# A decoder layer on eight cores: gate weights from four DRAM copies, one softmax step moved behind another, new instruction orders

## The chip, the cores and the metric

The kernel runs on all 8 cores of one Trainium2 chip. Each core works on 8 of the 64 sequences with its own copy of all parameters, and the cores exchange nothing. The time is that of the slowest core, in device microseconds (us). Each core has TensorE (PE) for matrix products, VectorE (DVE), ScalarE (ACT) and GpSimd (POOL) for elementwise work, and SyncE (SP), which here issues most of the DMAs. The engines run side by side and wait for each other by semaphores.

## What is computed

Per sequence of 128 tokens with 128 features, three residual steps, each followed by a layer norm:

- x = norm(x + attention(x)). 16 heads of 8 features, softmax within chunks of 16 tokens, once over neighbouring tokens and once over tokens three apart, with the same projections; the two results are summed and projected.
- x = norm(x + cross(x, ctx)). One head against 77 context rows of 96 features, plain softmax.
- x = norm(x + sum over 8 experts e of c_e(x) * down_e(silu(gate_e(x)) * up_e(x))). Every expert works on every token, hidden width 512. The gate weight c_e is the product of two softmaxes over the experts (router, and gating with temperature 0.1), normalised over the experts.

All in float32; the big products are made of three float32r products of high and low parts.

## The kernel before

**Units, slots, steps.** A core's 8 sequences are 4 units of two sequences. A unit goes through the two attentions and the router; its expert work is done in slots. Slots 0 to 3 do experts 0 to 3 for unit 0 alone, slots 4 to 15 do one expert for two neighbouring units at once, slots 16 to 19 do four experts for unit 3 alone. A slot has two or four steps, 64 in all; a step is a `gate`, an `up` and a `down` on PE (three matmuls or six for each, lines 626 to 628), a `silu` and a `high` on ScalarE (lines 853, 859), an `h` on VectorE (line 1049) and a `low` on GpSimd (line 1168). At the end of a slot VectorE multiplies the slot's result by the gate weights (`y`, line 1068), and GpSimd adds it to the unit's sum (`add`). At the end of a unit PE transposes the sum (`yt`), VectorE adds the residual (`r3`), GpSimd and ScalarE normalise (`pow3`, `fin`), and SyncE stores (`store`, line 435).

**Orders.** Each engine's steps are written out in ORDER, one list for each engine, and each engine runs its list in that order and stands at a step until its semaphores are there. So a step that waits holds up everything behind it in its list. `fill` is two matmuls on zeros that keep PE at work; `piece` on ScalarE and `lo` on GpSimd split the expert weights into high and low parts.

**Self attention.** For unit u: `q`, `k`, `vs` project; GpSimd masks the queries by head (`qe0`, `qe1`); PE makes the scores of the unit's first and second sequence (`sc0`, `sc1`, the last block of both in `scl`, line 474); VectorE subtracts the maxima (`sm0`, `sm1`, `sml`), ScalarE takes exponentials (`e0`, `e1`, `el`). Then `rs` on VectorE sums the rows and takes reciprocals (lines 962, 963). The scaling by the reciprocals is split: VectorE does the first sequence (`nm0`, line 968), GpSimd the second (`nm1`, line 1153), both released by `rs`. VectorE transposes into the cleared tile `wide` (`pz` on GpSimd clears it; `tr0`, `tr1`, line 979), and PE multiplies with V (`av0`, `av1`, line 578). Links (`lk`) make VectorE wait for its own results; LINKS_UNIT is their number in a unit.

**V rows.** Of units 0 and 1, V is brought into the chunk layout by PE (`v0` to `v4`, VectorE masks by head at line 940). Of units 2 and 3 it goes through DRAM: SyncE stores it (`vo`), loads it back with 18 DMAs of 64 KB (`vi`, line 405), each of which reads 16 rows four times over (the outermost dimension of its source is a broadcast of 4), and ScalarE masks it by head (`vm`, line 769), which `av0` needs.

**Gate weights.** After `rt` and `cw` a unit's gate weights lie turned in SBUF (`cwT`). SyncE writes them to DRAM (`cs`, line 411: four DMAs of 16 rows with 32 tokens each) into `cwd`, 16 rows of 128 tokens for each unit. Each slot then needs the rows of its expert on all 128 partitions: `share` (line 430) reads them with one DMA whose source is broadcast 128 times, for one unit (128 KB) or two (256 KB), into one or two of the eight parts of `cwb`; the `y` of the slot waits for the part's count (16 for each DMA).

**SyncE's other steps.** `xl` loads a later unit's input and context when `kv` of the unit two before is done; `xr` loads its rows when the second variance of that unit is there.

Of the kernel before, what the change touches and what calls it, by code (L numbers as in the profile page):

```python
# [40 lines left out]
VROUND = 4  # L41
NVR = -(-NBLK * U // VROUND)
# [27 lines left out]
        "down gate up gate up gate down down down up gate down up gate up gate down up gate up down gate down down up "  # L70
        "gate yt up gate up down down gate up gate up down down gate up gate up down down down gate down up gate up "
        "gate up down gate up gate down up down gate up down gate up down down gate up yt gate up gate down up gate "
        "down up down down down down yb yt"
    ),
    "ACT": (
# [7 lines left out]
        "high high silu silu high silu ln2:3 high high silu th:3 high x2t:3 silu silu cw:3 silu high silu high high "
        "high silu silu high silu high silu fin high high silu silu high silu silu high high high silu silu high silu "
        "silu high high silu high high silu silu high silu high high silu silu high silu silu high high high silu "
        "silu high high silu silu high silu high silu high high silu high silu fin high fin fin"
# [1151 lines left out]
```

## Time and profile before

| | us |
|---|---|
| median of 3 runs | 229.17 (227.5 to 230.42) |
| the profiled execution's own time | 229.04 |
| its span on the slowest core (core 2), first to last instruction | 227.3 |
| spans of the eight cores | 221.8 to 227.3 |
| busy on core 2: PE, VectorE, ScalarE, GpSimd | 207.4, 139.8, 147.2, 177.4 |

The profile is one execution, recorded on every core. "Busy" of PE includes matmuls that overlap in its pipeline. The granted clock is the share of full speed (2.4 GHz) that TensorE was allowed in a stretch; 0.5 is its lower level, 1.2 GHz. An arrow `<-` behind an idle time names what ended it. All times below count from the core's first instruction. Everything ahead of about 52 us, the first silu, prepares units 0 and 1; from there on expert steps and the attentions of units 2 and 3 are mixed.

### The profile page before, as it was taken

The page shows a single profiled execution, that of the slowest core. Times are in us where ns is not written, and L with a number is a line of the kernel's source. Part 1 is how long each engine was busy: PE and PEld are TensorE (multiplying, and loading weights), DVE is VectorE, ACT ScalarE, POOL GpSimd, SP SyncE. Part 2 cuts the span into 40 slices and gives each one's busy share as a digit, 9 for nine tenths or more (in the row PEclk, how much of TensorE's full clock was granted, in tenths as well). Part 3 has the DMA queues.
Part 4 walks back from the last instruction along what each step waited for, and adds up shares of the span by engine and source line. Part 5 has one row for each costly group of instructions (what it writes and reads, how often), then busy time and mean ns, then how long its engine had stood idle before and what let it go on. Part 6 is the DMA issues. An engine that isn't in the chain of part 4 may idle for free.

```text
span 227.3 us, 4095 instructions; the slowest of 8 cores (221.8 to 227.3 us)
## 1 busy us (share of the span) xinstructions
PE 207.4 (91%) x1386; PEld 175.6 (77%) x1386; DVE 139.8 (62%) x339; ACT 147.2 (65%) x298; POOL 177.4 (78%) x163
## 2 busy tenths in 40 slices
PE   7887867979999999999599999999999999999991
PEld 5576756859898996878387888888787778899980
DVE  0489998645787876887275627575364474433632
ACT  2449454868876997965767696669566365464642
POOL 2699928989988979998955685977867698779791
PEclk9999999999999999999979999999999999999998
DMA  6999930101524013523400290000012510100001
GB/s 129 288 306 321 336 106 0 34 0 46 63 94 120 31 52 23 61 91 102 74 3 0 12 174 3 0 1 0 1 37 41 171 55 14 35 0 0 4 25 46
DMA packets 13205, 16.48 MB, mean 73 GB/s; under 512 B 1504, under 2 KB 11904, under 8 KB 13184
## 3 DMA queue, kind: packets, MB, share of 16 engines
q1 hardware_dynamic: 12512, 15.00, 26.5%
q10 hardware_dynamic: 528, 0.63, 1.1%
q0 software_dynamic: 144, 0.59, 0.9%
q8 instruction: 11, 0.18, 0.3%
q14 instruction: 10, 0.08, 0.1%
HBM read 15.36 MB, written 0.85 MB: 71 GB/s over the span
## 4 chain that ended last, share of the span: by engine, by line
PE 50%; DVE 16%; DMA 9%; SPq 7%; POOL 7%; ACT 6%; issue 4%; POOLq 0%; DVEq 0%; ACTq 0%
PE ring L626 8%; PE ring L628 8%; PE ring L627 8%; SPq L405 6%; PE y_ps L626 4%; PE y_ps L628 4%; PE y_ps L627 4%; POOL hL L1168 3%; DMA Vst<-vd 3%; DMA cwb<-cwd 3%; PE pair L578 3%; DVE wide L979 3%; POOL wide L1142 2%; DMA xT<-xT_in 2%; DVE keys L962 2%
## 5 line engine op out<-in xcount | busy, mean ns | idle before, releaser
L1168 POOL TENSOR_TENSOR hL<-sh,hH 128x512 fp32r<-128x512 f32 x64 | 82.1, 1299 | 21.3 <-ACT hH L859 20.9
L1049 DVE TENSOR_TENSOR sh<-sh,ring 128x512 f32<-128x512 f32 x64 | 43.7, 685 | 45.5 <-ACT sh L853 30.3
L626 PE MATMUL ring<-x2H,wH 128*128 128x512 f32 (+1 forms) x160 | 59.1, 369 | 2.9 <-ACT sh L853 2.6
L853 ACT ACTIVATE sh<-ring 128x512 f32<-128x512 f32 x64 | 38.0, 597 | 31.1 <-PE ring L628 17.7
L628 PE MATMUL ring<-x2H,wL 128*128 128x512 f32 (+1 forms) x160 | 56.3, 352 | 0.0
L627 PE MATMUL ring<-x2L,wH 128*128 128x512 f32 (+1 forms) x160 | 56.0, 350 | 0.0
L859 ACT CAST hH<-sh 128x512 fp32r<-128x512 f32 x64 | 37.9, 617 | 7.8 <-DVE sh L1049 7.4
L626 PEld LDWEIGHTS ring<-x2H,wH 128*128 128x128 f32 x160 | 30.4, 190 | 8.8 <-ACT sh L853 4.2
L628 PEld LDWEIGHTS ring<-x2H,wL 128*128 128x128 f32 x160 | 30.5, 190 | 4.0
L627 PEld LDWEIGHTS ring<-x2L,wH 128*128 128x128 f32 x160 | 30.6, 191 | 3.5
L1129 POOL TENSOR_TENSOR wL<-wraw,wH 128x512 fp32r<-128x512 f32 x24 | 30.2, 1280 | 0.0
L626 PE MATMUL y_ps<-hH,wH 128*128 128x512 f32 (+1 forms) x80 | 29.1, 363 | 0.7 <-DVE yexp L1068 0.5
L628 PE MATMUL y_ps<-hH,wL 128*128 128x512 f32 (+1 forms) x80 | 27.8, 347 | 0.0
L627 PE MATMUL y_ps<-hL,wH 128*128 128x512 f32 (+1 forms) x80 | 27.8, 347 | 0.0
L1142 POOL TENSOR_TENSOR wide<-score,pa 128x1152 f32<-128x1152 f32 x8 | 17.3, 2183 | 6.7 <-ACT score L744 6.7
L626 PEld LDWEIGHTS y_ps<-hH,wH 128*128 128x128 f32 x80 | 15.1, 189 | 4.4 <-issue 1.1
L1068 DVE TENSOR_TENSOR yexp<-y_ps,cwb 128x256 f32<-128x256 f32 (+1 forms) x19 | 10.4, 548 | 12.1 <-PE y_ps L628 8.8
L628 PEld LDWEIGHTS y_ps<-hH,wL 128*128 128x128 f32 x80 | 15.1, 189 | 2.0
L627 PEld LDWEIGHTS y_ps<-hL,wH 128*128 128x128 f32 x80 | 15.1, 189 | 1.4
L578 PE MATMUL pair<-wide,Vst 128*128 128x128 f32 x112 | 14.4, 280 | 0.9 <-DVE wide L979 0.9
L1119 POOL TENSOR_TENSOR rstd<-vareps,minus_half 128x2 f32<-128x2 f32 x12 | 8.4, 702 | 8.2 <-DVE vareps L910 7.9
L578 PEld LDWEIGHTS pair<-wide,Vst 128*128 128x128 f32 x112 | 13.2, 193 | 1.1 <-DVE wide L979 1.1
(148 smaller groups left out, 342.7 us busy)
## 6 DMA issues: line engine op xcount, KB each, us to landing
wraw<-weights SPq DMA_DIRECT2D x8, 768.0 KB, 18.0
cwb<-cwd SPq DMA_DIRECT2D x12, 256.0 KB, 6.9
Vst<-vd SPq DMA_DIRECT2D x36, 64.0 KB
cwb<-cwd SPq DMA_DIRECT2D x8, 128.0 KB, 5.1
selR<-sel POOLq DMA_DIRECT2D x1, 576.0 KB, 8.5
xrow<-x_in SPq DMA_DIRECT2D x4, 128.0 KB, 6.5
pb<-packB ACTq DMA_DIRECT2D x1, 392.0 KB, 6.0
xT<-xT_in SPq DMA_DIRECT2D x3, 128.0 KB, 5.0
```

The source lines that it names most:

```text
L405: sp.dma_start(Vst[k][rows_half(s), U * j:U * (j + 1), :].rearrange("p b d -> p (b d)"), src[s].unsqueeze(0).broadcast_to([QUAD, CHUNK, TO ...
L578: mm(dst, Vst[k][:, U * j + b, :], Pt[k][:, b, j].rearrange("p s x k -> p x s k"), start=j == 0, stop=False)
L626: mm(dst, wH[(slice(None), *w)][:, a:a + P], rh, start=start, stop=False)
L627: mm(dst, wH[(slice(None), *w)][:, a:a + P], rl, start=False, stop=False)
L628: return mm(dst, wL[(slice(None), *w)][:, a:a + P], rh, start=False, stop=stop)
L853: sc.activation(sh[:, n % 4, :], ring[2 * at % 3][:, :], ACT.Silu).then_inc(silu_ready, 1)
L859: sc.copy(hH[:, n % 4, :], sh[:, n % 4, :]).then_inc(hH_ready, 1)
L1049: ve.tensor_tensor(sh[:, at % 4, :], sh[:, at % 4, :], ring[(2 * at + 1) % 3][:, :], ALU.mult)\
L1068: ins = ve.tensor_tensor(dst, src[:, 0:width], cwb[:, pos:pos + width, :, :], ALU.mult)
L1129: po.tensor_tensor(wL[:, n // 3, n % 3, :], wraw[:, n // 3, n % 3, :], wH[:, n // 3, n % 3, :].bitcast(F32), ALU.subtract).then_inc(piece_ ...
L1142: po.tensor_tensor(Qbd[k][:, b], Qr[k][:, b].rearrange("p j (s k) -> p (j s) k", s=WIN) .unsqueeze(2).broadcast_to([P, n, QUAD, CHUNK]), h ...
L1168: po.tensor_tensor(hL[:, n % 4, :], sh[:, n % 4, :], hH[:, n % 4, :].bitcast(F32), ALU.subtract)\
```

## The change

Three things change. `cwd` gets four copies: each `cs` DMA writes its rows four times, and each `share` issues one DMA per unit, whose source has the copy as its outermost dimension and each copy's rows 32 times; the count that `y` waits for becomes the number of such DMAs. `nm1` on GpSimd no longer waits for `rs` but for the end of `nm0`; `nm0` loses its link, and `tr0` waits for it instead. And all five orders are replaced by others that hold the same steps; "found with scatter in all times" says that the search for them varied the durations it assumed.

Of the orders, the parts that the prediction speaks of are shown.

```diff
+COPIES = 4
...
     "PE": (
-        "fill fill fill fill q:0 k:0 fill vs:0 q:1 sc0:0 sc1:0 scl:0 k:1 vs:1 v0:0 v1:0 v2:0 v3:0 sc0:1 sc1:1 v4:0 "
-        "scl:1 fill fill kv:0 av0:0 av1:0 wo:0 fill fill v0:1 v1:1 v2:1 v3:1 x1t:0 v4:1 qx:0 kv:1 sx:0 av0:1 pt:0 "
-        "ax:0 av1:1 fill fill fill fill x2t:0 wo:1 rt:0 q:2 k:2 gate up vs:2 gate up gate x1t:1 up gate qx:1 up sx:1 "
...
+        "q:0 k:0 fill fill fill vs:0 q:1 sc0:0 sc1:0 scl:0 v0:0 v1:0 k:1 fill fill v2:0 v3:0 sc0:1 vs:1 sc1:1 fill "
+        "v4:0 kv:0 scl:1 av0:0 av1:0 fill v0:1 fill wo:0 v1:1 fill fill v2:1 v3:1 x1t:0 v4:1 qx:0 kv:1 sx:0 av0:1 "
+        "pt:0 ax:0 av1:1 wo:1 x2t:0 fill fill fill rt:0 q:2 k:2 gate up vs:2 gate up gate x1t:1 up gate qx:1 up sx:1 "
...
     "ACT": (
...
-        "ln2:0 th:0 x2t:0 piece cw:0 q:2 silu vh:2 ln1:1 silu silu high x1t:1 qx:1 silu ex:1 kv:2 high high high e0:2 "
...
-        "pt:2 high silu piece piece high silu high high silu vm:3 silu ln2:2 silu silu high th:2 x2t:2 high high high "
...
+        "x2t:0 piece piece piece cw:0 q:2 silu ln1:1 silu vh:2 x1t:1 silu qx:1 silu ex:1 kv:2 high high high high "
...
+        "el:3 silu silu silu high high silu high pt:2 high silu high vm:3 high silu silu ln2:2 high th:2 oc0:3 high "
...
     "DVE": (
-        "k:0 vl:0 sm0:0 sm1:0 sml:0 v0:0 v1:0 rs:0 nm0:0 v2:0 v3:0 sm0:1 v4:0 tr0:0 tr1:0 sm1:1 sml:1 vl:1 rs:1 nm0:1 "
...
-        "sm1:2 sml:2 ax:1 y h rs:2 tl:1 nm0:2 rt:1 h h y h k:3 tr0:2 tr1:2 cw:1 y h oc1:2 wo:2 h h y sm0:3 sx:2 h "
...
+        "k:0 vl:0 sm0:0 sm1:0 sml:0 v0:0 v1:0 rs:0 v2:0 nm0:0 sm0:1 v3:0 tr0:0 v4:0 tr1:0 sm1:1 sml:1 vl:1 rs:1 nm0:1 "
...
+        "sm1:2 sml:2 ax:1 y h rs:2 tl:1 nm0:2 h h rt:1 y h k:3 tr0:2 y tr1:2 cw:1 h oc1:2 wo:2 h h sm0:3 y sx:2 h "
...
     "POOL": (
-        "qe0:0 qe1:0 qe0:1 qe1:1 pz:0 nm1:0 xb:0 lo:0 lo:1 lo:2 lo:3 pz:1 nm1:1 pow1:0 xb:1 lo:4 x1b:0 lo:5 lo:6 lo:7 "
...
+        "qe0:0 qe1:0 qe0:1 pz:0 qe1:1 nm1:0 lo:0 lo:1 lo:2 lo:3 xb:0 pz:1 nm1:1 pow1:0 xb:1 lo:4 lo:5 lo:6 lo:7 x1b:0 "
...
     "SP": (
-        "xl:0 xl:1 cs:0 vo:2 xr:0 share share vi:2 share share vo:3 xr:1 cs:1 share vi:3 share share cs:2 share share "
-        "share share store share cs:3 share share share share share share share share store store store"
+        "xl:1 xr:0 xl:0 cs:0 vo:2 share share vi:2 share cs:1 share vo:3 share xr:1 vi:3 share share share cs:2 share "
+        "share share share cs:3 store share share share share share share share share store store store"
...
-LINKS_UNIT, LINKS_FFN = 21, 3
+LINKS_UNIT, LINKS_FFN = 20, 3
...
-        cwd = nc.dram_tensor("cwd", [UNITS, E * U, P], F32, kind="Internal").ap()
+        cwd = nc.dram_tensor("cwd", [COPIES, UNITS, E * U, P], F32, kind="Internal").ap()
...
-        def cwb_uses(t):
-
-            return sum(cwb_at_slot(v) == cwb_at_slot(t) for v in range(t + 1))
+        def cwb_parts(t):
+
+            return sum(len(SLOTS[v][0]) for v in range(t + 1) if cwb_at_slot(v) == cwb_at_slot(t))
...
-                        sp.dma_start(cwd[u, :, BLK * i:BLK * (i + 1)], cwT[k][BLK * i:BLK * i + E * U, :])\
+                        sp.dma_start(cwd[:, u, :, BLK * i:BLK * (i + 1)].rearrange("r e t -> e r t"),
+                                     cwT[k][BLK * i:BLK * i + E * U, :].unsqueeze(1).broadcast_to([E * U, COPIES, BLK]))\
...
-                    sp.dma_start(cwb[:, at:at + len(us), :, :].rearrange("p s b t -> p s (b t)"),
-                                 cwd[us[0]:us[-1] + 1, U * e:U * (e + 1), :].rearrange("s b t -> s (b t)").unsqueeze(0)
-                                 .broadcast_to([P, len(us), TOKU])).then_inc(cwb_in[at], 16)
+                    for i, v in enumerate(us):
+                        sp.dma_start(cwb[:, at + i, :, :].rearrange("p b t -> p (b t)"),
+                                     cwd[:, v, U * e:U * (e + 1), :].rearrange("r b t -> r (b t)").unsqueeze(1)
+                                     .broadcast_to([COPIES, P // COPIES, TOKU])).then_inc(cwb_in[at], 16)
...
-                    dve.sem_inc(prec_ready[k], 1)
...
-                    lk(ve.tensor_tensor(v, v, prec[k][:, 0:NBLK * NQ].unsqueeze(2).broadcast_to([P, NBLK * NQ, CHUNK]),
-                                        ALU.mult))
+                    ve.tensor_tensor(v, v, prec[k][:, 0:NBLK * NQ].unsqueeze(2).broadcast_to([P, NBLK * NQ, CHUNK]),
+                                     ALU.mult).then_inc(n0_done[k], 1)
...
                     if b == 0:
                         dve.wait_ge(pz_ready[k], g + 1)
+                        dve.wait_ge(n0_done[k], g + 1)
...
-                    dve.wait_ge(cwb_in[pos], 16 * cwb_uses(n))
+                    dve.wait_ge(cwb_in[pos], 16 * cwb_parts(n))
...
                 elif name == "nm1":
-                    pool.wait_ge(prec_ready[k], g + 1)
+                    pool.wait_ge(n0_done[k], g + 1)
```

## Rows read from the trace of the kernel before

**Rows 1.** Spans of three of the eight cores.

```profile
core 2: 227.3 us, clock 0.988
...
core 4: 225.4 us, clock 0.989
...
core 6: 221.8 us, clock 0.995
```

**Rows 2.** Busy time by stretch: expert phase of cores 2 and 6.

```profile
core 2: us, PE busy (x) PEld busy (x) DVE busy (x) ACT busy (x) POOL busy (x), PEclk, DMA share, GB/s
...
53.00:216.00 163.00, 159.39 (x985) 135.25 (x985) 100.13 (x237) 112.83 (x214) 132.46 (x119) 0.99 0.22 46
...
53.00:211.00 158.00, 157.34 (x986) 134.03 (x985) 99.23 (x238) 112.52 (x213) 132.16 (x118) 1.00 0.17 47
```

**Rows 3.** PE, cores 2 and 4 (start us, us, instruction, idle before): the gap.

```profile
112.00 0.50 PE L626 MATMUL ring<-x2H,wH 128*128 128x512 f32 x1 [2.56 <-ACT sh L853]
...
111.98 0.50 PE L626 MATMUL ring<-x2H,wH 128*128 128x512 f32 x1 [2.39 <-ACT sh L853]
```

**Rows 4.** Busy time by stretch, core 2: behind that gap.

```profile
112.60:116.00 3.40, 3.40 (x11) 2.59 (x10) 3.34 (x6) 1.71 (x4) 1.71 (x3) 0.50 0.02 5
```

**Rows 5.** ScalarE in order of time, core 2, around that gap.

```profile
105.24 0.59 ACT L853 ACTIVATE sh<-ring 128x512 f32<-128x512 f32 x1
...
108.70 2.77 ACT L769 ACTIVATE Vst<-Vst,pa 128x576 f32<-128x576 f32 x4 [2.87 <-DMA Vst<-vd]
```

**Rows 6.** What ended ScalarE's waits at line 769, core 6.

```profile
  DMA Vst<-vd: 0.5, 1
```

**Rows 7.** SyncE's DMA issues in order of time, core 2.

```profile
82.15 1.71 SPq L411 DMA_DIRECT2D cwd<-cwT  x4
...
85.95 0.38 SPq L430 DMA_DIRECT2D cwb<-cwd  x1
...
86.44 15.85 SPq L405 DMA_DIRECT2D Vst<-vd  x18
```

**Rows 8.** Busy time by stretch, core 2: three stretches of DMA.

```profile
87.00:94.00 7.00, 6.78 (x92) 5.40 (x91) 4.86 (x11) 5.56 (x11) 6.71 (x8) 1.00 0.60 35
...
95.00:103.00 8.00, 7.67 (x35) 5.95 (x34) 6.67 (x11) 5.88 (x11) 7.82 (x8) 1.00 0.28 92
...
133.00:136.00 3.00, 3.00 (x15) 2.32 (x14) 1.01 (x3) 2.94 (x4) 2.95 (x3) 1.00 0.99 272
```

**Rows 9.** VectorE in order of time, core 2: nm0, units 0 to 2.

```profile
18.93 1.77 DVE L968 TENSOR_TENSOR score<-score,keys 128x576 f32<-128x576 f32 x1
...
31.22 1.78 DVE L968 TENSOR_TENSOR score<-score,keys 128x576 f32<-128x576 f32 x1
...
70.02 0.79 DVE L968 TENSOR_TENSOR score<-score,keys 128x576 f32<-128x576 f32 x1
```

**Rows 10.** GpSimd in order of time, core 2: nm1 of unit 1.

```profile
31.21 1.17 POOL L1153 TENSOR_TENSOR score<-score,keys 128x576 f32<-128x576 f32 x1 [3.02 <-DVEq L964]
```

**Rows 11.** VectorE in order of time, core 2: slot 11's y.

```profile
173.89 0.69 DVE L1068 TENSOR_TENSOR yexp<-y_ps,cwb 128x512 f32<-128x512 f32 x1 [0.36 <-DMA cwb<-cwd]
```

**Rows 12.** PE in order of time, core 2: first projections, scores.

```profile
5.08 1.30 PE L500 MATMUL pair<-xT,pa 128*128 128x288 f32 x2 [0.30 <-DMA xT<-xT_in]
...
12.21 1.74 PE L474 MATMUL ring<-keys,wide 128*64 128x64 f32 x40 [0.75 <-POOL wide L1142]
```

**Rows 13.** PE in order of time, core 6: first projection.

```profile
4.92 0.72 PE L500 MATMUL pair<-xT,pa 128*128 128x288 f32 x2
```

**Rows 14.** ScalarE in order of time, core 2: ahead of first silu.

```profile
48.52 0.62 ACT L845 CAST wH<-wraw 128x512 fp32r<-128x512 f32 x1
...
49.99 0.22 ACT L839 ACTIVATE lg<-lg 128x16 f32<-128x16 f32 x1 [0.84 <-DVE lg L1019]
```

**Rows 15.** VectorE in order of time, core 2: unit 0's second variance.

```profile
44.33 0.17 DVE L910 TENSOR_SCALAR vareps<-mv 128x2 f32<-128x2 f32 x1
```

**Rows 16.** DMA issues, core 2, 35 to 60 us: unit 3's input.

```profile
xT<-xT_in SPq DMA_DIRECT2D x1, 128.0 KB, 2.1
```

More of the change, by code:

```diff
@@ L70 @@
[L70 to L73, printed above, removed]
[1 row of a table added]
+        "pt:2 gate up gate down down down down up gate up gate up gate up down down gate up ax:2 gate up down gate "
@@ new lines @@
+        "down av0:3 av1:3 x2t:2 up gate down up wo:3 rt:2 down gate up down gate down up gate up x1t:3 down qx:3 gate "
+        "up gate sx:3 up down pt:3 down gate down up gate ax:3 up down gate down up gate up gate down up down gate up "
+        "yt x2t:3 gate down down up gate up down gate up gate down up gate down down up rt:3 gate down up gate down "
+        "up gate up down gate up gate up down down gate up down gate up gate up down down gate down up gate up down "
+        "gate up gate yt up gate down down down up gate up down gate up down gate up gate down up gate down down up "
@@ L74 @@
+        "gate up down down gate up gate up down down gate up gate up gate down down up yt gate up gate down up down "
+        "gate up down down down down yb yt"
     ),
     "ACT": (
[4 rows of a table removed]
-        "oc0:2 piece piece piece silu high silu ln1:2 x1t:2 high qx:2 silu ex:2 high high e0:3 e1:3 el:3 silu silu "
-        "pt:2 high silu piece piece high silu high high silu vm:3 silu ln2:2 silu silu high th:2 x2t:2 high high high "
-        "oc0:3 cw:2 silu ln1:3 silu high silu silu x1t:3 high high high qx:3 silu ex:3 silu silu high pt:3 silu high "
@@ L83 @@
[L83 to L86, printed above, removed]
+        "q:0 vh:0 q:1 e0:0 e1:0 el:0 k:1 piece vh:1 piece piece piece e0:1 piece kv:0 piece e1:1 el:1 oc0:0 oc1:0 "
@@ new lines @@
+        "piece piece piece piece ln1:0 x1t:0 piece qx:0 ex:0 piece kv:1 pt:0 piece piece piece oc0:1 oc1:1 ln2:0 th:0 "
+        "x2t:0 piece piece piece cw:0 q:2 silu ln1:1 silu vh:2 x1t:1 silu qx:1 silu ex:1 kv:2 high high high high "
+        "pt:1 e0:2 e1:2 el:2 silu ln2:1 th:1 high x2t:1 silu silu q:3 high high silu cw:1 vm:2 silu vh:3 silu high "
+        "piece high kv:3 oc0:2 piece piece piece piece ln1:2 silu x1t:2 high qx:2 silu ex:2 piece high high e0:3 e1:3 "
+        "el:3 silu silu silu high high silu high pt:2 silu high silu vm:3 high silu silu ln2:2 high th:2 oc0:3 high "
@@ new lines @@
+        "x2t:2 silu cw:2 high high silu silu high ln1:3 x1t:3 silu high qx:3 silu high ex:3 silu high pt:3 silu high "
+        "high silu silu high high silu high silu ln2:3 high silu th:3 x2t:3 silu high silu silu high high high fin "
+        "silu silu high cw:3 silu high high silu silu high high silu silu high high silu silu high high silu high "
+        "silu silu high silu high high silu silu high high silu silu high silu fin high silu high high silu silu high "
+        "high silu silu high high silu silu high high silu silu high high silu high silu high fin fin"
@@ L87 @@
     ),
     "DVE": (
[1 row of a table removed]
[1 row of a table added]
         "wo:0 v0:1 v1:1 v2:1 v3:1 v4:1 tr0:1 sx:0 pt:0 tr1:1 ax:0 tl:0 wo:1 rt:0 cw:0 h h k:2 h sx:1 pt:1 h sm0:2 "
[4 rows of a table removed]
[4 rows of a table added]
     ),
     "POOL": (
[3 rows of a table removed]
-        "add add xb:3 low low low low pow2:2 add lo:21 nm1:3 lo:22 lo:23 low low low low pow1:3 x1b:3 add low low low "
-        "low add low low low low pow2:3 add low low low low add pow3 add low low low low low low low low low add add "
-        "low low low add low low pow3 low low low low low low add low low low add low low low add low low low add low "
@@ L103 @@
-        "low add low add pow3 pow3"
[3 rows of a table added]
+        "lo:21 low low low low nm1:3 lo:22 x1b:2 add xb:3 pow2:2 low add lo:23 low low low low pow1:3 low low x1b:3 "
+        "low add low low low pow2:3 low low add low low pow3 low add low low low low add low add low low low low low "
+        "low low add low add low low pow3 low low low low add low low low add low low low low add low add low low low "
+        "add low low add pow3 pow3"
     ),
     "SP": (
-        "xl:0 xl:1 cs:0 vo:2 xr:0 share share vi:2 share share vo:3 xr:1 cs:1 share vi:3 share share cs:2 share share "
```

6 lines of the change are left out of this document (1 added, 5 removed), and 15 rows, old and new, of the table ORDER.

## The prediction

> **What bounds the kernel now.** I read the spans of the cores first, then PE's busy time in the expert phase, then the idle time in front of single instructions. The cores do the same work, yet their spans run from 221.8 to 227.3 us [rows 1], and the slowest sets the time. From the first expert to the last PE's matmuls follow each other, 157.34 of 158 us on core 6 and 159.39 of 163 on core 2 [rows 2], so a core is fast or slow by what interrupts PE. On core 2 one interruption stands out: 2.56 us idle at 112.00, ended by ScalarE's silu [rows 3], and behind it a stretch at half the granted clock, the 1.2 GHz level, 3.4 us long [rows 4], which costs half of that, 1.7 us. Core 6 has neither, and is 5.5 us shorter.
>
> The silu was late because ScalarE, which works in order, stood 2.87 us at `vm:3` (the mask on unit 3's V rows) for the DMA that brings those rows [rows 5]; core 6 stood there 0.5 us [rows 6]. SyncE's queue says why. The 18 loads (`vi:3`) are issued from 86.44, but a gate-weight broadcast (`share`, slot 4) lies right ahead of them [rows 7], and while it runs, from 87 to 94, the DMA engines are 60% busy and move 35 GB/s; the V loads behind it move 92 GB/s at a DMA share of 0.28, and broadcasts of the same shape reach 272 GB/s at another time [rows 8]. So 256 KB took 7 us, and 18 x 64 KB at 92 GB/s another 12.8, to 106.8; the mask began at 108.70, 1.9 us after that.
>
> Before the first expert the bound is VectorE's chain of softmax steps. There `nm0`, the scaling of batch 0, takes 1.77 and 1.78 us for units 0 and 1, and 0.79 for unit 2 [rows 9]. In the two long cases GpSimd's `nm1` starts in the same moment, having waited for VectorE's reciprocal [rows 10].
>
> **Part 1, `nm1` behind `nm0`.** The two no longer run together, so `nm0` should take its lone 0.79: 2 x 0.98 = 2.0 us off the chain. Against this, `nm1` ends later, but `tr1`, which needs it, stands behind other VectorE steps, and GpSimd idled 3.02 us ahead of `nm1:1` [rows 10]. The dropped link costs nothing: `tr0` now waits for the same result. Bounds: 0 (if the length had another cause) to -2.0; I take -2.0, since only the shared start sets the cases apart.
>
> **Part 2, the broadcast from four copies.** Writing the copies makes the `cs` rows four times as many, of 128 bytes; their four issues, now 1.71 us in all [rows 7], remain four. Each `share` reads one unit, so the 12 double ones become 24 DMAs: 12 more issues of 0.4 us [rows 7] on a queue that waits most of the time. The outermost dimension of the source is now 4, as it is in the V loads. Those move 92 GB/s on a DMA share that is 4.5 of 16 engines [rows 8], and I take the same for the new broadcasts: 128 KB in 1.4 us, a double slot in 2.85 instead of 7. Bounds: 16 engines at 272 GB/s (1.0 us) and the old 7 us. With 1.0 the V rows would land 1.9 us sooner still, ahead of need, so the sum would be the same. The Trainium skill (DMA: Bandwidth & Descriptors, Why a DMA increments its semaphore by 16 and not by 1) says that the number of engines is the largest up to 16 that divides the slowest dimensions of both sides; this speaks against the change, by 16 to 4 engines, and the V loads' share agrees with it.
>
> SyncE's order changes too. Ahead of `vi:3` stand the same steps as before, but `share` 3, `vo:3` and `xr:1` now come between `cs:1` and it. On VectorE a `y` step now precedes `cw:1`, at most 0.7 us [rows 11]. So `cs:1` is issued by 84.6 (82.15 + 1.71 + 0.7), is landed 2.1 us later as now (85.95 against 83.86), at 86.7; two broadcasts (0.8), `xr:1` (0.4), and `vi:3` is issued from 87.9 instead of 86.44. The broadcasts' data run from 88.1 (1.5 after issue, as now) to 91.0, the V loads for 12.8 us to 103.8, landed at 105.7 by the same 1.9. ScalarE was free at 105.83 [rows 5], and in the new order it does one more silu first. So the wait goes; I leave 0.3 us of PE idle time, bounds 0 and 2.56. That is -2.25 us, and on core 2 -1.7 more, as the half-clock stretch followed that idle time. Next late is `share` 5, behind the V loads: another 2.85 us, landed near 109, about when slot 5's sum needs it; this is rival C.
>
> **Part 3, the orders.** All orders hold the same steps. Where they change I cost four things. PE starts without warm-up fills: its first projection ran at the low level on core 2 even after eight fill matmuls, 1.30 us for two, against 0.72 on core 6 [rows 12, 13]. Now all cores start cold, and the fills stand behind it. The scores of batch 1 wait for GpSimd's masks, not for PE (0.75 us idle at 12.21 [rows 12]), which covers part. If the clock stays low until the scores, they start up to 2 us late; nearest is core 2 itself: +0.3 for it, +0.9 for cores that now start warm; bounds 0 and 2. Next, two more weight pieces of 0.62 us ahead of ScalarE's `cw:0`, where it idled 0.84 [rows 14]: +0.4, bounds 0 and 1.2. Third, unit 2's input load moves behind `xr:0`, so behind the variance at 44.33 [rows 15]; unit 3's landed in 2.1 us [rows 16], while PE wants it after `rt:0`, which follows a copy that ScalarE ends just past 48.52 [rows 14]: 4.2 us of cover, no cost; without it q:2 and all gates behind it would slip. Fourth, `store` 0 goes behind `cs:3`, so `share` 11 no longer queues behind an output that waits for normalisation; VectorE's 0.36 us wait [rows 11] goes: -0.2. For the rest of the shuffle no row gives a price. Outside the stall PE idles 0.7 to 1.1 us in the whole expert phase [rows 2], so a gain is at most 1; a loss can be a stall like today's, 2.6 + 1.7. I take 0, nearest to most of the trace, and keep the ends.
>
> **Sum.** Core 2: 227.3 - 2.0 + 0.3 + 0.4 - 2.25 - 1.7 - 0.2 = 221.85. Core 4, where the stall is 2.39 us [rows 3] and which is counted here without a half-clock stretch behind it: 225.4 - 2.0 + 0.9 + 0.4 - 2.1 = 222.6. The slowest should be near 222.5. The profiled execution took 229.04, 1.7 more than its span and within 0.1% of the median of 229.17, so 222.5 + 1.7 = 224.2 us, 2.2% below the median.
>
> **Rivals.** A is this forecast, range 222 to 225.5. B: the cold start eats what part 1 gives. For it: nothing warms PE before 5 us. Against: core 2 starts cold now and loses under 1 us to core 6. B is its upper bound, 2 us where A takes 0.9: 224.2 + 1.1 = 225.3. C: the stall stays or moves, to slot 5's sum behind `share` 5, or to a spot that the new order makes; with 2.3 us idle and the clock's 1.7 on one core at least: 224.2 + 4.0 = 228.2. For it: several steps have under 1 us of cover. Against: core 6 runs the whole phase almost unbroken [rows 2]. D, slower: the broadcast's slowness lies not in many engines reading one line but in the transfer itself. A byte took 0.60/35 against 0.28/92 of engine time, 5.6 times as much [rows 8]. On four engines it would then move 92/5.6 = 16 GB/s, 16 us for `share` 4, and the V rows would land 13 us later than in A, 10 later than now: 224.2 + 2.3 + 1.7 + 10 = 238. It decides at 7.5 us for slot 4's two broadcasts; above that the change loses here. For it: nothing shows what a packet waited for. Against: the V loads read each row four times at full rate, and the same broadcast reached 272 GB/s.
>
> **Chances.** A 0.55, B 0.15, C 0.22, D 0.08. The time is A's, 224.2. The range takes in A, B and most of C: 221.8 to 228.2; D and C's end stay out. A 2% step, about what a measurement of this kernel can tell from no change, lies at 224.6, inside A: three quarters of A fall below it, a third of B, none of C or D: 0.46 faster, 0.46 within, 0.08 slower.
>
> **What would show it.** Right: `nm0` at 0.79 in all units; DMA at 90 GB/s, not 35, while slot 4's broadcasts run; ScalarE's wait at `vm:3` under 0.5 us on all cores; no PE idle time over 1 us between the first and the last silu; first silu near 51.5 on core 2. Wrong: `nm0` still at 1.77; scores later than 14.5 (B); a VectorE wait for cwb, or half-clock stretches in the expert phase (C); the broadcasts over 7.5 us (D).

## The result, and the profile after

The changed kernel takes 227.38 us (median of 13 runs) against 229.94 for the kernel before on the same chips: ratio 0.9899, 95% interval 0.9864 to 0.9934. That is a gain of 1.0%, where 2.2% was forecast, and it lies inside what the prediction counted as no change. Two of the 13 runs, 246.69 and 229.47, count as slow (in the first the cores of one die had a lower clock), and the ratio leaves them out. The profiled execution took 227.38, its slowest span is 225.6.

The spans of this one execution show that the gain is there on some cores and missing on others (which cores changes: the next execution had 221.3 on core 1 and 225.2 on core 7). Spans of three cores of the changed kernel:

```profile
core 1: 225.6 us, clock 0.983
core 2: 219.5 us, clock 0.994
core 5: 218.7 us, clock 0.993
```

Core 2, the slowest before [rows 1], is 7.8 us shorter; core 1 is 1.5 longer than in the profile before. Busy time by stretch of cores 1 and 5, the expert phase (us, PE, PEld, DVE, ACT, POOL busy, PEclk, DMA share, GB/s):

```profile
53.00:216.00 163.00, 157.29 (x979) 134.66 (x978) 97.92 (x236) 113.09 (x211) 131.77 (x120) 0.98 0.16 46
49.30:207.70 158.40, 157.45 (x989) 134.42 (x988) 99.10 (x238) 114.85 (x216) 133.43 (x120) 1.00 0.16 48
```

Core 5 runs unbroken, as core 6 did before [rows 2]. Core 1 has the interruption of rows 3 to 5 again, at another place. ScalarE and PE in order of time (start, us, instruction, idle before and what ended it), then the stretch behind them on the same core:

```profile
72.98 0.20 ACT L843 ACTIVATE lg<-lg 128x16 f32<-128x16 f32 x1
78.77 1.44 ACT L772 ACTIVATE Vst<-Vst,pa 128x576 f32<-128x576 f32 x2 [5.59 <-DMA Vst<-vd]
...
81.69 1.19 PE L581 MATMUL pair<-wide,Vst 128*128 128x128 f32 x4 [5.47 <-ACT Vst L772]
...
78.10:84.90 6.80, 3.21 (x15) 3.25 (x16) 3.77 (x12) 6.10 (x10) 0.10 (x1) 0.50 0.07 19
```

This is `vm:2`, the mask on unit 2's V rows: ScalarE waits 5.59 us for the DMA, PE stands 5.47 us ahead of `av0:2`, and 6.8 us at half the granted clock go with it. Over the eight cores the PE gap is 3.19, 5.47, 0.64, 1.23, 3.11, 0.63, 1.16 and 4.07 us (cores 0 to 7); the four with more than 3 us have spans of 223.5 to 225.6. In the kernel before nothing waited there. ScalarE came to `vm:2` on core 1 at 76.47, without idle time:

```profile
76.47 2.78 ACT L769 ACTIVATE Vst<-Vst,pa 128x576 f32<-128x576 f32 x4
```

The last V row had landed at 76.44 there, by the trace's semaphore updates; on the eight cores the V rows landed 0.0 to 2.1 us before ScalarE came. In the changed kernel ScalarE was free at 73.18 on core 1, and the V rows landed at 78.75: the need came 3.3 us earlier, the rows 2.3 us later.

On the four slow cores VectorE waits at the same place, 2.1 to 4.5 us, for slot 2's broadcast, which is issued behind the V loads; `tr1:2` and `cw:1` stand behind that wait. So the late V loads hold up two engines at once.

SyncE's issues on core 1, and the DMA in the same stretches of core 1 and then core 2 (busy time by stretch):

```profile
48.98 1.76 SPq L412 DMA_DIRECT2D cwd<-cwT  x4
52.06 0.34 SPq L392 DMA_DIRECT2D vd<-x  x1
52.59 1.25 SPq L433 DMA_DIRECT2D cwb<-cwd  x2
53.99 18.63 SPq L406 DMA_DIRECT2D Vst<-vd  x18
...
54.00:64.00 10.00, 9.98 (x126) 9.15 (x125) 7.92 (x23) 8.66 (x16) 9.82 (x9) 1.00 0.21 24
65.00:77.00 12.00, 11.14 (x78) 10.03 (x77) 8.81 (x16) 6.85 (x16) 11.76 (x9) 1.00 0.28 90
...
54.00:59.00 5.00, 4.97 (x83) 4.53 (x81) 3.51 (x9) 4.44 (x9) 4.94 (x5) 1.00 0.22 54
```

The two broadcasts of slots 0 and 1, 128 KB each, took the ten microseconds from 54 to 64 on core 1, at 24 GB/s; on core 2 five, at 54 GB/s. Behind them run unit 2's 18 V loads at 90 GB/s, as before [rows 8]. The forecast for the broadcasts was 92. From the issue of slot 1's broadcast to its landing it took 6.8 to 12.1 us over the eight cores, against 6.1 to 7.7 before. Slot 4's two took 6.7 to 9.8 us from the first issue to the last landing, where the single one before took 6.5 to 9.4: no faster. (Landings here and below are the last semaphore update of a transfer in the trace.)

The rows that answer to [rows 5, 9, 10, 12], core 2: ScalarE at `vm:3`, VectorE's `nm0` of units 0 and 1, GpSimd's `nm1`, and PE's first projection and first scores.

```profile
104.64 2.78 ACT L772 ACTIVATE Vst<-Vst,pa 128x576 f32<-128x576 f32 x4 [0.19 <-DMA Vst<-vd]
...
19.00 0.75 DVE L970 TENSOR_TENSOR score<-score,keys 128x576 f32<-128x576 f32 x1
29.43 0.76 DVE L970 TENSOR_TENSOR score<-score,keys 128x576 f32<-128x576 f32 x1
...
19.83 1.17 POOL L1156 TENSOR_TENSOR score<-score,keys 128x576 f32<-128x576 f32 x1 [1.74 <-DVE score L970]
...
4.73 1.30 PE L503 MATMUL pair<-xT,pa 128*128 128x288 f32 x2 [4.73 <-DMA xT<-xT_in]
...
10.39 3.24 PE L477 MATMUL ring<-keys,wide 128*64 128x64 f32 x72
```

`vm:3` no longer waits (0.19 us here, 0.05 or less on the others), `nm0` is at 0.75, and the first silu comes at 50.12 on the mean of the cores, against 52.56 before (core 2: 50.00, where 51.5 was forecast).

### The profile page after: what moved, and what is told of

It is laid out like the page before. It is cut to its first block, busy times and chain, and to the rows that moved or that the text cites. A ratio compares the mean times of both kernels' runs of the same rounds, so it can differ in the third digit from the quotient of the medians.

```text
span 225.6 us, 4108 instructions; the slowest of 8 cores (218.7 to 225.6 us)
## 1 busy us (share of the span) xinstructions
PE 206.0 (91%) x1386; PEld 176.0 (78%) x1386; DVE 136.2 (60%) x339; ACT 148.1 (66%) x298; POOL 176.9 (78%) x163
## 4 chain that ended last, share of the span: by engine, by line
PE 64%; DVE 10%; SPq 7%; ACT 7%; DMA 5%; POOL 3%; issue 2%; POOLq 0%; ACTq 0%; DVEq 0%
PE ring L629 11%; PE ring L631 11%; PE ring L630 11%; SPq L406 7%; PE y_ps L629 6%; PE y_ps L631 6%; PE y_ps L630 6%; PE pair L581 4%; DMA Vst<-vd 3%; DVE wide L982 3%; DMA xT<-xT_in 1%; DVE Vst L943 1%; PE pair L477 1%; ACT keys L810 1%; DVE smax L952 1%
## 5 line engine op out<-in xcount | busy, mean ns | idle before, releaser
L631 PE MATMUL ring<-x2H,wL 128*128 128x512 f32 (+1 forms) x160 | 55.6, 348 | 0.0
L862 ACT CAST hH<-sh 128x512 fp32r<-128x512 f32 x64 | 38.7, 619 | 9.9 <-DVE sh L1052 9.6
L1132 POOL TENSOR_TENSOR wL<-wraw,wH 128x512 fp32r<-128x512 f32 x24 | 30.7, 1300 | 0.0
L581 PE MATMUL pair<-wide,Vst 128*128 128x128 f32 x112 | 15.9, 299 | 6.0 <-ACT Vst L772 5.5
L581 PEld LDWEIGHTS pair<-wide,Vst 128*128 128x128 f32 x112 | 14.6, 209 | 6.4 <-issue 5.7
L1071 DVE TENSOR_TENSOR yexp<-y_ps,cwb 128x256 f32<-128x256 f32 (+1 forms) x19 | 10.4, 547 | 12.4 <-PE y_ps L631 7.9
L848 ACT CAST wH<-wraw 128x512 fp32r<-128x512 f32 x24 | 13.7, 617 | 0.1
```

The source lines that it names most:

```text
L581: mm(dst, Vst[k][:, U * j + b, :], Pt[k][:, b, j].rearrange("p s x k -> p x s k"), start=j == 0, stop=False)
L631: return mm(dst, wL[(slice(None), *w)][:, a:a + P], rh, start=False, stop=stop)
L848: sc.copy(wH[:, n // 3, n % 3, :], wraw[:, n // 3, n % 3, :]).then_inc(piece_hi, 1)
L862: sc.copy(hH[:, n % 4, :], sh[:, n % 4, :]).then_inc(hH_ready, 1)
L1132: po.tensor_tensor(wL[:, n // 3, n % 3, :], wraw[:, n // 3, n % 3, :], wH[:, n // 3, n % 3, :].bitcast(F32), ALU.subtract).then_inc(piece_ ...
```

## The experiments

Theory T: the start and `vm:3` were gained, and `vm:2` gives most of it back, because unit 2's V loads stand behind slow broadcasts and did not move forward with the rest. All ratios below are to the kernel before, run on the same chip.

### The three parts one by one

`nm1` behind `nm0` alone:

```diff
-                    pool.wait_ge(prec_ready[k], g + 1)
+                    pool.wait_ge(n0_done[k], g + 1)
```

> The kernel before with only nm1 put behind nm0 (old orders, one copy). Theory T (the changed kernel gains its start and the stall at unit 3's V rows, and gives it back in a new stall at unit 2's V rows): nm0 takes 0.79 in units 0 and 1, first silu about 2 us earlier than before (near 51.0), and since SyncE's chain to unit 2's V loads moves with it, no new stall at vm:2; the stall at vm:3 stays; time 227.5 to 228.5, ratio about 0.992. Rival O (the early start came from the orders): first silu within 0.5 us of before, ratio 0.998 to 1.002.

Measured: 226.64 us, ratio 0.9868 (0.9805 to 0.9931), 0.5% better than the expected 0.992. First silu 50.29 on the mean, 2.3 us earlier. VectorE on core 2, and ScalarE's wait at `vm:3` on core 0:

```profile
19.69 0.76 DVE L967 TENSOR_TENSOR score<-score,keys 128x576 f32<-128x576 f32 x1
30.73 0.76 DVE L967 TENSOR_TENSOR score<-score,keys 128x576 f32<-128x576 f32 x1
...
105.11 2.77 ACT L769 ACTIVATE Vst<-Vst,pa 128x576 f32<-128x576 f32 x4 [2.63 <-DMA Vst<-vd]
```

In the old order, with nothing else changed, `nm0` falls from 1.77 to 0.76, so the shared start was the cause. The `vm:3` stall stays on five cores (0.9 to 2.6 us), and no core waits over 0.4 us at `vm:2`. Rival O falls.

The new orders alone:

> The kernel before with only the five new orders (old nm1, one copy, 16-engine broadcasts). Theory T: nm0 still at 1.77, first silu 0.5 to 1.5 us earlier than before; the wait at vm:3 is gone by the order of SyncE and ScalarE, a wait at vm:2 of 0 to 3 us comes; ratio 0.985 to 1.0. Rival O: first silu near 50 as in the changed kernel. Rival F (the four copies removed the vm:3 stall, not the orders): vm:3 still waits 2 to 3 us and the time is that of before or above.

Measured: 227.25 us, ratio 0.9873 (0.9826 to 0.9921). First silu 52.27 on the mean: 0.3 earlier, so the orders' own start is neither the gain that O wanted nor the loss that the prediction put on the cold start. `vm:2` does not wait (0.23 at most). VectorE's `nm0` of unit 1 on core 2 and ScalarE's `vm:3` on core 0:

```profile
30.45 1.78 DVE L968 TENSOR_TENSOR score<-score,keys 128x576 f32<-128x576 f32 x1
...
110.26 2.77 ACT L769 ACTIVATE Vst<-Vst,pa 128x576 f32<-128x576 f32 x4 [3.37 <-DMA Vst<-vd]
```

So T's claim that the orders end the `vm:3` wait was wrong: it is 1.8 to 3.4 us on six cores. Rival F's first half, that it remains, came true; its second, that the time would not fall, did not. Which of the reordered steps gives the 1.3% these runs do not separate.

The four copies alone (four `cs` copies, one `share` for each unit, as in the change):

> The kernel before with only the four copies and one broadcast per unit (old orders, old nm1). Theory T2 (the copies help where slot 4's double broadcast lies ahead of unit 3's V loads, and harm where the broadcasts of slots 0 to 2 lie before and beside unit 2's, since they take four engines there, the same that the V loads use): first silu as before (52 to 53), wait at vm:2 2 to 5 us on several cores, wait at vm:3 under 0.5 us, ratio 0.99 to 1.005. Rival N (copies harm only in company with the earlier start): wait at vm:2 under 1 us, vm:3 gone, ratio 0.975 to 0.985.

Measured: 232.0 us, ratio 1.0104 (1.003 to 1.0178): the copies by themselves make the kernel 1% slower, a little more than T2 gave. ScalarE at `vm:2` on core 2, and the half-clock stretch that goes with it:

```profile
81.80 2.77 ACT L772 ACTIVATE Vst<-Vst,pa 128x576 f32<-128x576 f32 x4 [5.27 <-DMA Vst<-vd]
...
83.60:90.40 6.80, 5.69 (x27) 5.72 (x28) 0.69 (x1) 6.71 (x16) 3.83 (x4) 0.50 0.18 47
```

The wait at `vm:2` is 1.25 to 5.27 us on seven cores with the old start, so it needs no earlier start. `vm:3`, which T2 had under 0.5, still waits 0.6 to 2.1 us on four.

The change without the copies (new orders, `nm1` behind `nm0`, one copy):

> The changed kernel without the four copies: one copy, one 16-engine broadcast per slot, new orders and nm1 behind nm0. Theory T, in which the four-engine broadcasts of slots 0 and 1 hold up unit 2's V loads behind them: the V loads end 2 to 6 us sooner after their issue, the wait at vm:2 falls below 1.5 us on every core, ratio to before 0.97 to 0.98. Rival S (the broadcasts are slow on 16 engines too, and the V loads' own 13 us make the stall): the wait at vm:2 stays at 2 to 5 us on some cores, ratio 0.985 to 1.0.

Measured: 222.79 us, ratio 0.9702 (0.9649 to 0.9754): 2.0% better than with the copies. ScalarE at `vm:2` and `vm:3` on core 0, and the DMA while the broadcasts of slots 0 and 1 run:

```profile
74.12 2.77 ACT L769 ACTIVATE Vst<-Vst,pa 128x576 f32<-128x576 f32 x4 [1.03 <-DMA Vst<-vd]
106.39 2.77 ACT L769 ACTIVATE Vst<-Vst,pa 128x576 f32<-128x576 f32 x4 [1.86 <-DMA Vst<-vd]
...
54.00:59.00 5.00, 4.98 (x83) 4.44 (x81) 3.48 (x9) 4.59 (x10) 4.95 (x5) 1.00 0.95 34
```

`vm:2` waits 1.03 us at most; `vm:3` still waits, up to 2.60 us (core 5), and no half-clock stretch follows. The 16-engine broadcast holds the engines at 0.95 for 34 GB/s, worse for each byte than slot 4's before (0.60 for 35 [rows 8]). But slots 0 and 1 pay for it once: with one copy slot 1's broadcast lands 0.3 to 0.5 us behind slot 0's on every core, here as in the kernel before, and with four copies 1.3 to 6.0 us behind it. So slot 1 has landed at 55.6 to 61.0 here, and at 60.0 to 65.4 in the changed kernel.

### What the four engines cost beside the V loads

The change with the broadcasts of slots 0 to 3 reading copy 0 alone, on 16 engines:

```diff
-    cwd[:, v, ...].unsqueeze(1).broadcast_to([COPIES, P // COPIES, TOKU])
+    cwd[0, v, ...].unsqueeze(0).broadcast_to([P, TOKU]) if n < ALONE else (as before)
```

> The changed kernel in which the broadcasts of slots 0 to 3 read copy 0 alone, 128 times, so on 16 engines; all later ones as in the changed kernel. Theory T2: wait at vm:2 as without copies (0 to 1.1 us), wait at vm:3 as in the changed kernel (under 0.3 us), no half-clock stretch after the first silu, spans 218 to 221, ratio 0.962 to 0.972. Rival (the four writes of each row, not the reads, delay what is behind): vm:2 still waits 2 us or more, ratio 0.985 to 0.995.

Measured: 225.66 us, ratio 0.9845 (0.979 to 0.99). `vm:2` is gone (0.53 at most), as T2 said; but `vm:3` waits 1.3 to 4.3 us on seven cores, which T2 had excluded. ScalarE on core 4:

```profile
107.71 2.77 ACT L774 ACTIVATE Vst<-Vst,pa 128x576 f32<-128x576 f32 x4 [4.32 <-DMA Vst<-vd]
```

So T2's second half falls. A likely reason, which no run tests alone: in the changed kernel `vm:2` had already made ScalarE late by the time it came to `vm:3`. Wherever the first V loads come in time, the second are late, whatever the copies: up to 2.60 us with one copy above, 4.32 here, and 4.41 and 2.97 in the next two runs.

One fact of the engines belongs here. While slot 2's broadcast overlapped the V loads, core 7 of the one-copy kernel moved 138 GB/s; core 2 of the changed kernel stayed at 88:

```profile
65.00:67.00 2.00, 1.98 (x17) 1.77 (x15) 1.93 (x4) 1.27 (x4) 1.77 (x3) 1.00 0.42 138
67.00:69.00 2.00, 1.93 (x14) 1.62 (x14) 1.56 (x3) 1.55 (x5) 1.83 (x2) 1.00 0.27 88
```

Where both transfers use four engines, the rate stays that of the V loads alone; where one uses sixteen, it is higher. The Trainium skill (DMA: Bandwidth & Descriptors, Why a DMA increments its semaphore by 16 and not by 1) says that a DMA on k engines takes the lowest-numbered k; by that two four-engine transfers share the same four, and the two rates, 88 and 138, fit it. On that reading the four-engine broadcasts queue ahead of and beside the V loads on the only engines that those use.

### Why a broadcast is slow

Slots 0 and 1 reading rows of an input that nothing writes:

```diff
+    packA[0:COPIES, 0:TOKU].unsqueeze(1).broadcast_to([COPIES, P // COPIES, TOKU]) if n < 2 else (as before)
```

> The changed kernel with the broadcasts of slots 0 and 1 reading four rows of the packed parameters, an input that nothing writes, in place of the gate weights (so the gate weights of unit 0's experts 0 and 1 are left out); same shape, four engines. Theory W (the 20 to 50 packets a us between 54 and 60 come from reading DRAM shortly after it was written): 90 or more packets a us from the first one on, both broadcasts done in 3 us, unit 2's V loads start 2 to 6 us sooner after their issue, wait at vm:2 falls by as much, time 222 to 224. Rival K (all eight cores broadcasting at once, whatever they read): the rate stays at 20 to 60, time 226 to 229.

Measured: 225.81 us (2 runs), ratio 0.9849 (0.9759 to 0.9938). The DMA of core 1 in that stretch, and `vm:3` on core 6:

```profile
54.00:58.00 4.00, 3.97 (x74) 3.58 (x74) 2.51 (x7) 3.97 (x9) 3.93 (x4) 1.00 0.27 65
...
107.98 2.77 ACT L774 ACTIVATE Vst<-Vst,pa 128x576 f32<-128x576 f32 x4 [4.41 <-DMA Vst<-vd]
```

65 GB/s instead of 24, and no wait at `vm:2` on any core, but not the full 90: slot 1's broadcast lands 5.5 to 5.9 us after its issue, not in 3. Theory W is half right, and the time did not follow, since `vm:3` came back (0.4 to 4.4 us). The rows read also lie elsewhere in DRAM, so the run does not show that the fresh writing is what slows the others.

Sixteen copies in place of four (`COPIES = 16`):

> The changed kernel with 16 copies in place of four, so that a broadcast uses 16 engines and each reads its own copy; V loads as in the changed kernel. Theory T3 (broadcasts are slow because they read rows that have just been written, not because there are four engines or many readers of a line, and more copies only mean more small writes): the broadcasts of slots 0 and 1 still take 4 us or more, vm:2 or vm:3 waits 1 to 4 us on several cores, ratio 0.98 to 1.0. Rival E (it was the four engines): the broadcasts take under 2 us, both waits under 0.5 us, ratio 0.96 to 0.97.

Measured: 223.27 us, ratio 0.9756 (0.9689 to 0.9823), between the two. The stretch and `vm:3` on core 1:

```profile
54.00:58.00 4.00, 3.98 (x64) 3.56 (x63) 2.51 (x7) 3.66 (x8) 3.98 (x4) 1.00 0.39 62
...
106.42 2.77 ACT L772 ACTIVATE Vst<-Vst,pa 128x576 f32<-128x576 f32 x4 [2.93 <-DMA Vst<-vd]
```

Slot 1's broadcast lands 3.6 to 5.7 us after its issue, not in under 2, and nothing waits at `vm:2`; `vm:3` waits 1.0 to 3.0 us on six cores. Sixteen engines with a copy each help (which of the two does is not separated), but even they move only 62 GB/s at first.

### The V loads on 16 engines

The V rows of units 2 and 3 in 24 DMAs whose outermost dimension is 16 partitions, in place of 18 with a broadcast of 4 outermost; the same bytes:

```diff
-    for s in range(WIN):   # for each of 9 blocks j
-        sp.dma_start(Vst[k][rows_half(s), U*j:U*(j+1), :]..., src[s].unsqueeze(0).broadcast_to([QUAD, CHUNK, TOKU]))
+    for x in range(QUAD):  # for each half s; near, far and tail rows
+        rows = slice(CHUNK * (QUAD * s + x), CHUNK * (QUAD * s + x + 1))
+        sp.dma_start(Vst[k][rows, U*lo:U*hi, :].rearrange("p (j b) d -> p j (b d)", b=U), src)
```

> The changed kernel with the V rows of units 2 and 3 loaded by 24 DMAs of 16 partitions, the partition outermost, in place of 18 of 64 partitions with a broadcast of 4 outermost: the same bytes in descriptors of 1 to 3 KB. Theory T: they spread over 16 engines and land in 4 to 6 us instead of 13; no wait over 0.3 us at vm:2 or vm:3, no half-clock stretch after the first silu; spans near 219.5 on all cores, time about 221.3, ratio 0.962 to 0.97. Rival: the PE gap at unit 2's av0 has another cause and stays, ratio 0.985 to 0.995. A second rival: the loads do run on 16 engines but collide with the broadcasts, which come late at a y; ratio 0.98 to 1.0.

Measured: 223.25 us, ratio 0.971 (0.9649 to 0.977). DMA issues of core 0 from 48 to 78 us (KB each, median us from issue to landing), SyncE's issue of unit 2's 24 loads on core 0, and core 5 from first to last silu:

```profile
Vst<-vd SPq DMA_DIRECT2D x8, 64.0 KB, 2.4
...
Vst<-vd SPq DMA_DIRECT2D x8, 48.0 KB, 2.7
Vst<-vd SPq DMA_DIRECT2D x8, 32.0 KB, 2.3
...
53.55 13.30 SPq L404 DMA_DIRECT2D Vst<-vd  x24
...
52.60:210.30 157.70, 157.24 (x989) 134.35 (x988) 99.05 (x238) 114.97 (x216) 133.40 (x120) 1.00 0.20 48
```

Each load lands 2.3 to 2.7 us after its issue, in the median. The Trainium skill, in the same section, says that the number of engines is the largest up to 16 that divides the slowest dimensions. The trace agrees: it has 16 semaphore updates for each of the 24 loads, and 5 for each of the 18 before. T's "4 to 6 us instead of 13" did not come for the set, since the issue of 24 loads alone takes 13.30 us. But the loads no longer trail their issue: unit 2's V rows have landed 2.0 to 4.7 us before ScalarE comes, where in the changed kernel they landed 0.7 to 5.6 us after it. The broadcasts gain too: slot 1's, still on four engines, lands 6.5 to 7.9 us after its issue. No core has a PE gap over 0.52 us in the expert phase or a half-clock stretch after the first silu (a wait of 0.79 us at `vm:3` on core 7 reached no PE); spans are 218.7 to 221.3. T's cause is confirmed: with nothing changed but the V loads, the changed kernel gains its missing 2%. The time is 2 us above T's figure; the profiled execution's slowest core, core 5, lost it before the first silu (52.59).

The same V loads in the kernel before, with `nm1` behind `nm0`:

> The kernel before (old orders with the warm-up fills ahead, one copy) with nm1 behind nm0 and the V rows loaded by 24 DMAs with the partition outermost. Theory T2: neither vm:2 nor vm:3 waits, spans 218 to 221 as on the cores of the nm1-only kernel that had no stall, ratio 0.957 to 0.968. Rival: the V loads on 16 engines hold up the broadcasts, VectorE waits for cwb, ratio 0.975 to 0.985.

Measured: 228.85 us, ratio 0.9971 (0.9919 to 1.0023), outside both expectations, although neither `vm:2` nor `vm:3` waits. VectorE on core 5:

```profile
169.26 0.69 DVE L1066 TENSOR_TENSOR yexp<-y_ps,cwb 128x512 f32<-128x512 f32 x1 [2.47 <-DMA cwb<-cwd]
```

That is slot 11's `y`, the wait of [rows 11], 0.36 us then: its broadcast is issued behind output store 0. PE stands 1.7 to 2.5 us on six cores, four of them with half-clock stretches behind it. A second wait, for slot 12's broadcast, follows at 176 to 180 on five cores (1.2 to 4.3 us). So with the V loads out of the way the old order shows what it had hidden. With store 0 moved behind `cs:3`, as in the new order:

> The kernel with old orders, nm1 behind nm0 and 24 V loads (which waited 2 us for slot 11's gate weights at 167), with output store 0 moved behind cs:3 in SyncE's order, so that slot 11's broadcast has no DRAM write ahead of it. Theory (a broadcast is slow because it runs right behind a write to DRAM, even of other rows): slot 11's broadcast then runs at over 200 packets a us, no y wait at 167; the wait for slot 12's weights near 174 (behind cs:3) stays at 1 to 2.5 us; ratio 0.975 to 0.985. Rival (one copy read by 16 engines is slow anyway): slot 11's broadcast still takes 5 us or more, but starts sooner.

Measured: 223.71 us, ratio 0.9792 (0.9725 to 0.986). The wait of 167 to 171 is gone, and the one for slot 12 stays, up to 3.98 us. VectorE on core 7, and two stretches of DMA on core 0, the broadcasts of slots 8 to 10 and then slot 11's:

```profile
175.54 0.42 DVE L1066 TENSOR_TENSOR yexp<-y_ps,cwb 128x256 f32<-128x256 f32 x1 [3.98 <-DMA cwb<-cwd]
...
127.00:129.00 2.00, 2.00 (x10) 1.68 (x10) 0.32 (x2) 1.95 (x3) 2.00 (x2) 1.00 1.05 267
136.00:142.00 6.00, 6.00 (x30) 4.97 (x29) 3.07 (x8) 4.14 (x8) 5.86 (x6) 1.00 0.90 45
```

The time went as expected, but not for the stated reason: slot 11's broadcast has no write ahead of it now and is as slow as ever, 45 GB/s; it is only early enough. The rival was right on that.

### One copy, four or sixteen, with early V loads

One copy:

> New orders, nm1 behind nm0, one copy with 16-engine broadcasts, and the V rows in 24 DMAs. Theory T3 (the copies only matter through what they do to the V loads behind them; with V loads that land 10 us early they cost and give nothing): same spans as the 24-DMA kernel with four copies, 218.5 to 221.5, no wait at vm:2 or vm:3, ratio 0.962 to 0.975. Rival (16-engine broadcasts and 16-engine V loads hold each other up): a VectorE wait for cwb of over 1 us, ratio 0.975 to 0.985.

Measured: 223.68 us, ratio 0.9772 (0.9723 to 0.982). VectorE and PE on core 7, and the DMA ahead of them:

```profile
175.72 0.42 DVE L1066 TENSOR_TENSOR yexp<-y_ps,cwb 128x256 f32<-128x256 f32 x1 [2.85 <-DMA cwb<-cwd]
...
176.62 0.41 PE L683 MATMUL y_ps<-pb,ysum 128*128 128x128 f32 x2 [1.83 <-DVE ysum L1068]
...
168.00:175.00 7.00, 6.79 (x30) 5.27 (x29) 2.06 (x3) 3.93 (x7) 3.53 (x3) 1.00 0.94 41
```

T3 was wrong that copies give nothing: the broadcast of slot 12 is late with one copy, and PE stands 0.6 to 1.8 us on six cores. In time the two are not apart: the interval overlaps that of four copies (0.9649 to 0.977). The rival's wait came, though not from the V loads. Four copies with four fills ahead of `q:0`:

```diff
-        "q:0 k:0 fill fill fill vs:0 ...
+        "fill fill fill fill q:0 k:0 fill fill fill vs:0 ...
```

> The changed kernel with the V rows in 24 DMAs and four fills back ahead of q:0 on PE. Theory T3 with the cold start as a cost of its own: the granted clock rises at 4 to 7 us instead of 7.5 to 14, first silu 48.5 to 50.5 on all cores instead of 49.2 to 52.6, slowest span 219 to 220.5, ratio 0.955 to 0.967. Rival (the early fills only move the low clock to a later stretch, as in the kernel before at 31 to 39 us): half-clock stretches come back before 40 us, first silu unchanged on the mean, ratio 0.967 to 0.975.

Measured: 221.81 us, ratio 0.9692 (0.9637 to 0.9748). The DMA of core 7 in the same stretch, and PE on core 0:

```profile
168.00:175.00 7.00, 7.00 (x33) 5.72 (x31) 2.59 (x5) 3.84 (x7) 4.05 (x4) 1.00 0.21 49
...
10.46 0.85 PE L513 MATMUL pair<-pb,xT 128*128 128x128 f32 x4 [3.58 <-DMA pb<-packB]
```

49 GB/s on 0.21 of the engines against 41 on 0.94: four copies are a little faster in all, and no core's PE gap is over 0.52 us (a wait of 1.38 us at `vm:3` on core 5 costs PE 0.38). By the length of the fill's matmuls, 628 ns and then about 395, PE comes up to speed at 4 to 7 us, as expected, but the first silu stays at 50.69 on the mean (50.57 without fills), as the rival said. What goes with single late cores (52.6 and 52.7 on cores 0 and 2 here) is the parameter load `packB`, for which PE waits 3.58 and 2.20 us; a granted clock of 0.50 follows that wait (from 10.9 to 14.3 on core 0).

One copy with fills:

> As the one before, with one copy and 16-engine broadcasts. Theory T3: the same time as with four copies, within 0.5 us, ratio 0.955 to 0.967. Rival: the four copies help once the V loads are out of the way (no y waits); then this one is 0.5 to 2 us slower than its four-copy pair.

Measured: 223.35 us, ratio 0.9761 (0.9706 to 0.9815): 1.5 us slower than its four-copy pair on the same chip, as the rival had it (the intervals overlap), with PE gaps of 1.1 to 2.4 us at the same place on seven cores. Sixteen copies, without and with fills:

> The changed kernel with 16 copies (broadcasts on 16 engines, each reading its own copy) and the V rows in 24 DMAs. If the two stalls that were found (V rows late at vm:2 or vm:3, and unit 3's gate weights late at slot 12 with one copy) are all that is lost between first and last silu: no PE idle time over 0.6 us after the first silu, 157.5 to 158.5 us from first to last silu on every core, spans that differ only by the first silu, ratio 0.96 to 0.97. Rival (16-engine broadcasts disturb the V loads or each other): a wait of over 1 us somewhere, ratio 0.97 to 0.98.

> As the one before, with four fills ahead of q:0. If the cold start costs what the spread of the first silu shows: granted clock up by 7 us, slowest first silu 0.5 to 1.5 us earlier than without fills, ratio 0.957 to 0.967. Rival: some cores fall back to the low clock at 10 us behind the fills, with the first silu near 52.6, and the time is the same as without.

Measured: 222.9 us, ratio 0.9739 (0.9688 to 0.9789), and 222.76 us, 0.9725 (0.969 to 0.976). Both have PE gaps of 0.7 to 1.5 us at 175 on six cores, so the first expectation was wrong; with fills one core also waits 3.0 us at `vm:3`. VectorE on core 3 of the one without fills:

```profile
175.82 0.42 DVE L1069 TENSOR_TENSOR yexp<-y_ps,cwb 128x256 f32<-128x256 f32 x1 [2.19 <-DMA cwb<-cwd]
```

First silu 49.91 and 49.86 on the mean: the fills are worth nothing, against the second expectation. Five kernels lie within each other's intervals at 0.969 to 0.974 (four copies with early V loads, with and without fills; one copy with the old V loads; 16 copies with early V loads, with and without fills), about 2% faster than the changed kernel and 3% faster than the kernel before. The one with fills and four copies has the lowest median, 221.81.

## Why the prediction was wrong, step by step

- **`nm1` behind `nm0`: right.** `nm0` takes 0.75, and alone it moved the first silu by 2.3 us where 2.0 was forecast.
- **The broadcast's rate: wrong, the step that failed.** "Those move 92 GB/s ... and I take the same for the new broadcasts: 128 KB in 1.4 us, a double slot in 2.85" put the V loads' rate on a transfer of the same shape. Slots 0 and 1 measured 24 GB/s (core 1) and 54 (core 2), 10 and 5 us for 256 KB, where the bounds held "the old 7 us" as the worst; slot 4's two landed 6.7 to 9.8 us after their issue, no sooner than the single one before (6.5 to 9.4). Rival D had named the mechanism (the slowness lies in the transfer, not in 16 readers of one line), at too high a price: not 16 GB/s but 24 to 54. Copies alone cost 1.0%, 2.4 us, and 2% beside the other two parts, where the term stood at -2.25 and -1.7.
- **Unit 2's V loads: not costed.** The cover was worked out for `vi:3` at `vm:3` only. `vi:2` had the same 13 us and broadcasts ahead of it, and its cover before was 0.0 to 2.1 us. The earlier start alone does not use it up, since SyncE's steps move with it (0.35 us of wait at most with `nm1` alone); the copies, which land slot 1's broadcast up to 12.1 us after its issue, do. This is rival C, "to a spot that the new order makes", at 228.2; the time came out at 227.38. But the spot was made by the copies, not the orders: they alone leave at most 0.23 us there, with `nm1` 1.03.
- **`vm:3`: right in the trace, for a reason that was only part of it.** The wait fell to 0.19, but not because slot 4's broadcasts got faster, and with `vm:2` freed it came back, up to 4.41.
- **The clock: right.** In the changed kernel half-clock stretches go with the four PE gaps of more than 3 us, for 3.4 or 6.8 us, and with no shorter one.
- **The cold start and the pieces, +0.7 to +1.3: too dear.** PE does start slowly on all cores (1.30 us for the first two matmuls of the projection on each, 0.65 to 1.30 before; the granted clock reads 1.00 there, so only the lengths show it), but the orders alone brought the first silu 0.3 us earlier.
- **Store 0 behind `cs:3`, -0.2: much too small** once the earlier stalls are gone; in that state it moved the ratio from 0.9971 to 0.9792.
- **The undisturbed sum: too high.** 221.85 was forecast for core 2; it measured 219.5 with a 0.64 us gap. The forecast of 224.2 missed because it took the slowest core for as free of stalls as that one; that this sum was 2.35 us too high hid part of the miss, which is luck.

What stays open is why a broadcast begins slowly. Four engines on one copy each (24 to 54 GB/s), 16 on one copy (34), 16 on a copy each (62) and four on input rows (65) are all below 90 in the same stretch. The V loads on the same four engines may be part of it, since the broadcasts landed sooner once those were spread. Rows just written may make it worse, as the input suggests; a write ahead is not needed, as slot 11 shows; slots 8 to 10, directly behind another broadcast, reached 267. That all cores broadcast at about the same time was not tried apart.

## What to carry to other kernels

Before taking a gain upstream, list every transfer that the steps behind it wait for, with the time between its landing and its use; one with no slack eats the gain, whatever stall you removed. Look at a DMA's outermost dimension: two transfers with four in front seem to share four engines, and putting 16 in front of the V loads, with no other change, brought the V rows from 0.7 to 5.6 us after their need to 2.0 to 4.7 us ahead of it, though their issue still takes 13 us. A rate measured on one transfer is not that of another of the same shape, and a change that pays late in a kernel (slot 12) can cost more early (slots 0 and 1): time the parts alone.
